# A graph attention layer: the detours of the step loop at other steps, the overflow check inside the loop, the bank ring from another first bank

## The chip, the cores and the metric

One Trainium2 chip, the same program on its 8 cores, each with one graph of the batch. The metric is the device time of the slowest core in microseconds (us), the median of several executions. The engines are TensorE (PE in the profile, its weight loads PEld), VectorE (DVE), ScalarE (ACT), GpSimd (POOL) and SyncE (SP), which issues most DMAs. A "q" behind an engine's name in a row means its sequencer, the part that fetches instructions, waits and branches.

## The reference, cut to what matters

Per graph there are 1500 nodes with 64 features, 4 heads of 16.

```python
h = relu(layernorm(x))
f_self, f_other, feats = h @ attention_kernel, h @ attention_kernel_2, h @ kernel   # each per head
scores = f_self @ f_other.T                       # 4 heads x 1500 x 1500
masked = leaky_relu(adj * scores, 0.2) / sqrt(16)
attn   = softmax(masked + where(adj == 0, -1e9, 0))
out    = x + relu(attn @ feats + bias)
```

## The kernel before, in words

The 1500 nodes are 12 tiles of 125. The main loop makes 72 **steps**: 3 chunks of 500 destination nodes, in each 12 source tiles (a chunk and a tile are a *unit*), in each 2 pairs of heads. Step i works on one score tile of 125 x 500 for two heads, in two PSUM banks:

- PE writes the *first scores* of step i + 2 (`first_scores`, 2 matmuls with `self_4k`, 4 times the scores s);
- DVE takes relu of them and adds the mask (`relu_mask`, L816 over both banks in one instruction where the two banks lie side by side, else two of L822);
- PE adds the *second scores* (`second_scores`, 2 matmuls with `self_k`) on top, so that the bank holds relu(4s) + s + mask, and ACT takes exp of 0.05 times each bank (0.2 for the leaky relu, 1/4 for the root of 16) (`exps`, L669, two instructions) into `probs`;
- PE sums exp times `feats` into the chunk's accumulator bank (`sum_half`, L1055): each unit has two halves by columns, 4 matmuls each (8 records in the trace), and one half is issued in each step from step 2 on.

PE's order in step i is second(i), first(i + 2), then one half sum. Seven banks of PSUM go round as a ring (`next_bank`, `after`), the eighth is the accumulator; at the end of a chunk the next accumulator is taken out of the ring and DVE transposes the old one (`turn`, L828). `bank_free` makes PE wait for whoever read the bank last.

Some **detours** stand in the loop's first steps (`PE_AT`): the projections of the second and third chunk of source nodes. "hT" turns the normalised input (4 matmuls), "proj" makes the attention projections (2 matmuls), "feats" the features (8 matmuls); ACT reads each result between the two exps of that step (`read_now`). "proj" is parted into a high and a low fp16 half: before, ACT copies it to `proj_sb` (L646), POOL makes `high` (L509) and `low` (L512), and SP spreads both over the partitions with DMAs (`spread`, L417), OTHER ahead of SELF. first_scores(8) waits for OTHER of chunk 1 and first_scores(16) for that of chunk 2.

Ahead of the loop PE makes 13 matmuls on zeros (`WARM`), turns the first 500 nodes (hT 0), and makes four "early" projections (L962). ACT reads each into `high`, DVE adds a correction (`stack`, L792) and makes a copy times 4 (`early_times_4`, L797).

Behind the last sum, PE makes the **overflow check**: `make_norm` (7 matmuls, L988 and L990), ACT sums what exceeds a bound (L652), PE turns it (`turn_top`, L995) and DVE writes `flag` (L858). Each engine loads the flag into a register (`by_flag`, L381) and branches over a long guarded block, the exact path, which these inputs never take (L1098 on PE, L897 on DVE). Beside the check, DVE turns the last accumulator, divides, adds bias and x (`end`), and SP and ACT store the two halves of the last chunk.

```python
            for i in range(STEPS + 2):                    # PE, before
                if i < STEPS:
                    second_scores(i)
                if i in PE_EARLY:
                    prepare(PE_AT[i])
                if i + 2 < STEPS:
                    first_scores(i + 2)
```

## Time and profile before

| | |
|---|---|
| median of 3 runs | 112.12 us (111.88 to 112.22) |
| the profiled execution, its own time | 112.58 us |
| its span, slowest core (core 7) | 110.7 us |
| spans of the 8 cores | 109.3 to 110.7 us |
| PE busy | 98.6 us, 89% of the span |
| DVE busy | 94.8 us, 86% |
| ACT busy | 88.6 us, 80% |
| POOL busy | 65.6 us, 59% |
| PE's granted clock, mean | 0.979 of full |

The span runs from the first to the last instruction of the core; what lies between it and the execution's own time is outside every engine. Busy shares are averages over a head, a loop and a tail with different limits. In the rows, "[0.46 <-DMA x]" is idle time of the engine ahead of the row and what ended it.

### The profile page before, as it was taken

The page shows a single profiled execution, that of the slowest core. Times are in us where ns is not written, and L with a number is a line of the kernel's source. Part 1 is how long each engine was busy: PE and PEld are TensorE (multiplying, and loading weights), DVE is VectorE, ACT ScalarE, POOL GpSimd, SP SyncE. Part 2 cuts the span into 40 slices and gives each one's busy share as a digit, 9 for nine tenths or more (in the row PEclk, how much of TensorE's full clock was granted, in tenths as well). Part 3 has the DMA queues.
Part 4 walks back from the last instruction along what each step waited for, and adds up shares of the span by engine and source line. Part 5 has one row for each costly group of instructions (what it writes and reads, how often), then busy time and mean ns, then how long its engine had stood idle before and what let it go on. Part 6 is the DMA issues. An engine that isn't in the chain of part 4 may idle for free.

```text
span 110.7 us, 2592 instructions; the slowest of 8 cores (109.3 to 110.7 us)
## 1 busy us (share of the span) xinstructions
PE 98.6 (89%) x937; PEld 34.4 (31%) x937; DVE 94.8 (86%) x116; ACT 88.6 (80%) x174; POOL 65.6 (59%) x102
## 2 busy tenths in 40 slices
PE   5989888979999999999999999999999999998200
PEld 2345343332423333333333333333333333333000
DVE  3694999867869999999999999999999999991800
ACT  2529869997879999997899999999889999997200
POOL 6329907970899959989989999982993000000000
PEclk9999999999999999999999999999999999999965
DMA  3999961423733499864072000001001000000020
GB/s 93 204 283 329 327 207 48 96 69 89 312 94 87 94 384 344 292 200 185 0 266 110 0 0 0 6 0 47 3 6 47 0 0 6 0 0 0 3 59 6
DMA packets 4035, 11.90 MB, mean 107 GB/s; under 512 B 818, under 2 KB 2546, under 8 KB 4018
## 3 DMA queue, kind: packets, MB, share of 16 engines
q1 hardware_dynamic: 3714, 11.40, 31.8%
q10 hardware_dynamic: 304, 0.30, 1.2%
q8 instruction: 8, 0.13, 0.5%
q14 instruction: 9, 0.07, 0.2%
HBM read 10.27 MB, written 0.39 MB: 96 GB/s over the span
## 4 chain that ended last, share of the span: by engine, by line
PE 64%; POOL 9%; DMA 9%; DVE 5%; issue 3%; ACT 3%; SPq 2%; ACTq 1%; DVEq 0%; POOLq 0%
PE ring_ps L1016 32%; PE ring_ps L1055 31%; DMA w_sb<-w 5%; DMA other_k<-low 3%; POOL high L509 3%; DVE ring_ps L816 2%; SPq L417 2%; POOL mask L525 2%; ACT probs L669 1%; ACT proj_sb L646 1%; POOL low L512 1%; POOL w_low L480 1%; DVE turned L828 1%; PE ring_ps L965 1%; POOL parted L494 1%
## 5 line engine op out<-in xcount | busy, mean ns | idle before, releaser
L669 ACT ACTIVATE probs<-ring_ps 125x500 f32<-125x500 f32 x142 | 76.0, 585 | 7.3 <-PE ring_ps L1016 3.6
L816 DVE SCALAR_TENSOR_TENSOR ring_ps<-ring_ps,mask 125x1000 f32<-125x1000 f32 x63 | 71.5, 1200 | 3.3 <-PE ring_ps L1016 1.7
L1055 PE MATMUL ring_ps<-probs,feats 125*32 125x256 f32 (+1 forms) x576 | 45.1, 386 | 0.5 <-ACT probs L669 0.2
L1016 PE MATMUL ring_ps<-self_k,other_k 64*125 64x500 f16 x144 | 30.6, 422 | 0.7 <-DVE ring_ps L816 0.7
L1016 PE MATMUL ring_ps<-self_4k,other_k 64*125 64x500 f16 x144 | 27.5, 377 | 1.5 <-DVE self_4k L797 0.5
L525 POOL TENSOR_SCALAR mask<-adj_f 125x500 bf16<-125x500 f32 x36 | 21.1, 608 | 2.1 <-DMA adj_f<-adj_t 1.3
L1055 PEld LDWEIGHTS ring_ps<-probs,feats 125*32 125x32 f32 x576 | 11.4, 108 | 25.0 <-issue 14.5
L1016 PEld LDWEIGHTS ring_ps<-self_k,other_k 64*125 64x125 f16 x144 | 9.5, 129 | 29.3 <-DVE ring_ps L816 24.4
L1016 PEld LDWEIGHTS ring_ps<-self_4k,other_k 64*125 64x125 f16 x144 | 10.8, 130 | 4.2 <-ACT probs L669 2.4
L822 DVE SCALAR_TENSOR_TENSOR ring_ps<-ring_ps,mask 125x500 f32<-125x500 f32 x18 | 11.4, 680 | 0.1
L509 POOL TENSOR_SCALAR high<-proj_sb 128x500 f16<-128x500 f32 x2 | 3.0, 1484 | 6.6 <-ACT proj_sb L646 6.6
L1063 PE MATMUL ring_ps<-warm 128*128 128x512 bf16 x13 | 5.7, 632 | 1.2 <-DVE warm L861 1.2
L555 POOL TENSOR_TENSOR norm_sq<-clipped 128x500 bf16<-128x500 f16 x6 | 6.1, 1019 | 0.5
L571 POOL TENSOR_TENSOR rec<-den,minus_one 128x16 f32<-128x16 f32 x2 | 5.9, 2932 | 0.2
L517 POOL TENSOR_SCALAR self_4k<-self_k 128x1000 f16<-128x1000 f16 x2 | 5.4, 2710 | 0.2
L828 DVE STREAM_TRANSPOSE turned<-ring_ps 128x512 f32<-128x512 f32 x3 | 2.1, 708 | 2.6 <-PE ring_ps L1055 2.6
L552 POOL TENSOR_SCALAR clipped<-high 128x500 f16<-128x500 f16 x6 | 3.6, 603 | 0.5
L962 PE MATMUL ring_ps<-hT,w_sb 128*128 128x500 f32 x8 | 3.6, 591 | 0.3 <-ACT hT L626 0.3
L1063 PEld LDWEIGHTS ring_ps<-warm 128*128 128x128 bf16 x13 | 1.8, 144 | 4.3 <-issue 3.0
L687 ACT ACT_TABLE_LOAD x1 | 1.3, 1283 | 2.0 <-issue 2.0
L477 POOL TENSOR_SCALAR w_kept<-w_sb 128x192 f32<-128x192 f32 x1 | 0.5, 497 | 3.7 <-DMA w_sb<-w 3.7
L792 DVE SCALAR_TENSOR_TENSOR self_k<-high,minus_low,ring_ps 128x500 f16<-128x500 f16 x2 | 1.5, 728 | 1.4 <-ACT high L633 1.4
(100 smaller groups left out, 60.6 us busy)
## 6 DMA issues: line engine op xcount, KB each, us to landing
adj_f<-adj_t SPq DMA_DIRECT2D x9, 1000.0 KB, 7.0
x_sp<-x_spans SPq DMA_DIRECT2D x1, 384.0 KB, 14.1
x_sb<-x SPq DMA_DIRECT2D x1, 256.0 KB, 4.1
out<-res SPq DMA_DIRECT2D x2, 128.0 KB, 1.7
other_k<-high SPq DMA_DIRECT2D x4, 62.5 KB, 2.0
other_k<-low SPq DMA_DIRECT2D x4, 62.5 KB, 2.0
self_k<-high SPq DMA_DIRECT2D x4, 62.5 KB, 2.6
self_k<-low SPq DMA_DIRECT2D x4, 62.5 KB, 2.4
```

Of the source, the lines that this page charges most:

```text
L509: nc.gpsimd.tensor_scalar(high[:, BLOCKS + k - 1, :], proj_sb[:, k - 1, :], 1.0, None, ALU.mult)\
L517: nc.gpsimd.tensor_scalar(self_4k[:, k, :, :], self_k[:, k, :, :], 4.0, None, ALU.mult)\
L525: nc.gpsimd.tensor_scalar(mask[:, u, :], adj_f[0:P, g % ADJ_RING, CN * m:CN * m + CN], -1.0, MASK, ALU.add, ALU.mult).then_inc(mask_made, 1)
L552: nc.gpsimd.tensor_scalar(clipped[:, :], high[:, n, :], CLIP, -CLIP, ALU.min, ALU.max)\
L555: nc.gpsimd.tensor_tensor(norm_sq[:, n, :], clipped[:, :], clipped[:, :], ALU.mult)\
L571: nc.gpsimd.tensor_tensor(rec[:, c, :], den[:, c, :], minus_one[:, :], ALU.pow).then_inc(den_g, 1)
L669: nc.scalar.activation(probs[:, i % RING, hh, :], bank_of(("score", i, hh))[0:P, 0:CN], ACT.Exp, scale=EXP_SCALE).then_inc(exp_made, 1)
L816: ins = nc.vector.scalar_tensor_tensor(both, both, 0.0, mask[:, i // PAIRS, :].unsqueeze(1).to_broadcast([P, 2, CN]), ALU.max, ALU.add)
L822: ins = nc.vector.scalar_tensor_tensor(one, one, 0.0, mask[:, i // PAIRS, :], ALU.max, ALU.add)
L1016: ins = mm(bank_of(("score", i, hh))[0:P, 0:CN], other_k[rows(hh), m // JT, pr, tile(m % JT)], moving[rows(hh), c, pr, :], start=first, st ...
L1055: ins = mm(acc_of(c)[32 * h:32 * h + OC, part], feats[:, m, h, :], probs[:, (PAIRS * u + pr) % RING, hh, part], start=m == 0 and half == 0 ...
L1063: mm(acc_of(n % CHUNKS), warm[:, 0:128], warm[:, :], start=True, stop=True)
```

## The change

- **Order of the detours.** hT of chunk 2 goes from step 6 to 4, proj from 8 to 7; all detours now stand behind the first scores (`PE_EARLY` is gone). ACT reads a detour behind both exps of its step (`ACT_AT`), not between them.
- **Banks.** The ring is started from another first bank, so that the head's uses follow it; a detour in the loop takes `next_bank` itself, the bank that the first scores of the next step use, where it took the one two further on.
- **proj.** ACT makes `high` itself. For chunk 1, DVE makes `low` out of PSUM behind relu_mask(2) (`take_low`); the bank is free only then, and feats of step 1 uses that bank. For chunk 2 ACT makes `high` and `proj_sb`, POOL makes `low`.
- **Head.** One warm matmul fewer; ACT's table load for Exp stands ahead of reading hT; `stack` writes `self_4k` at once, and the two copies (`quarter_self`) come behind relu_mask(0); DVE's `var_e` of chunk 2 goes to ACT; POOL's order of masks and normalisation changes.
- **The overflow check.** norm goes to step 51 on PE, its reading behind exps(52) on ACT, top to step 54, the flag behind relu_mask(56) on DVE. The flag is loaded ahead of the last turn on DVE, ahead of the last store on ACT and SP, and right behind the last sum on PE. The branches stay the last thing.
- `probs` has 8 buffers for 6. Half sums: one in each step from 2 on, as before (`NO_SUM`, `TWO_SUMS` are empty).

```diff
-RING = 6
+RING = 8
...
-PE_AT = {0: ("proj", 1), 1: ("feats", 1), 6: ("hT", 2), 8: ("proj", 2), 10: ("feats", 2)}
-PE_EARLY = (6, 8, 10)
-LATE_PROJ_AT = 5
+PE_AT = {0: ("proj", 1), 1: ("feats", 1), 4: ("hT", 2), 7: ("proj", 2), 10: ("feats", 2), 51: ("norm",), 54: ("top",)}
+ACT_AT = {**{i: PE_AT[i] for i in (0, 1, 4, 7, 10)}, 52: ("norm",)}
+DVE_AT = {2: ("proj", 1), 56: ("top",)}
+NO_SUM, TWO_SUMS = (), ()
+LATE_PROJ_AT, LATE_TIMES_4_AT = 11, {13: 1, 19: 2}
...
-SUM_LAG, TURN_LAG = 2, 3
-WARM, WARM_HT = 13, 2
+WARM, WARM_HT = 12, 2
 FIRST_BANK = 5
-OTHER_BANK = {("hT", 0): 0, ("early", 0): 1, ("early", 1): 2, ("early", 2): 3, ("early", 3): 4, ("feats", 0): 7,
-              ("hT", 1): 4, ("proj", 1): 7, ("feats", 1): 7}
+IN_FRONT = (("hT", 0), None, ("early", 0), ("early", 1), ("early", 2), ("early", 3), ("hT", 1))
+OTHER_BANK = {use: (FIRST_BANK + n) % (BANKS - 1) for n, use in enumerate(IN_FRONT)}
+OTHER_BANK.update({("feats", 0): BANKS - 1, ("proj", 1): BANKS - 1, ("feats", 1): BANKS - 1})
...
-        USES = [("hT", 0), ("hT", 1)] + [PE_AT[i] for i in sorted(PE_AT)] + [("norm",), ("top",)]
+        USES = [("hT", 0), ("hT", 1)] + [PE_AT[i] for i in sorted(PE_AT)]
+
+
+        def sums_at(i):
+            return 0 if i < 2 or i in NO_SUM else 2 if i in TWO_SUMS else 1
+
+        SUM_STEP = [i for i in range(STEPS + 8) for _ in range(sums_at(i))][:2 * UNITS]
+        FIRST_SUM = [SUM_STEP[CHUNK_STEPS * c] for c in range(CHUNKS)]
+        TURN_AT = {SUM_STEP[CHUNK_STEPS * (c + 1) - 1] + 2: c for c in range(CHUNKS - 1)}
...
-            IN_ORDER += own + later if i in PE_EARLY else later + own
-            if i % CHUNK_STEPS == SUM_LAG:
-                IN_ORDER.append(("acc", i // CHUNK_STEPS))
-            if i >= CHUNK_STEPS and i % CHUNK_STEPS == TURN_LAG:
-                IN_ORDER.append(("turned", i // CHUNK_STEPS - 1))
-        IN_ORDER += [("norm",), ("top",)]
+            IN_ORDER += later + own
+            if i in FIRST_SUM:
+                IN_ORDER.append(("acc", FIRST_SUM.index(i)))
+            if i in TURN_AT:
+                IN_ORDER.append(("turned", TURN_AT[i]))
...
-                take(use, OTHER_BANK.get(use, after(after(next_bank)) if use in PE_AT.values() else next_bank))
-                if use == ("norm",):
-                    next_bank = after(next_bank)
+                take(use, OTHER_BANK.get(use, next_bank))
...
             elif last[0] == "proj":
-                eng.wait_ge(proj_copied, last[1])
+                if last[1] == 1:
+                    eng.wait_ge(low_made[0], 1)
+                else:
+                    eng.wait_ge(proj_copied, 1)
...
+            go = by_flag(sp)
...
-            go = by_flag(sp)
             all_stored(sp)
...
-            def part_proj(k):
-                pool.wait_ge(proj_copied, k)
-                nc.gpsimd.tensor_scalar(high[:, BLOCKS + k - 1, :], proj_sb[:, k - 1, :], 1.0, None, ALU.mult)\
-                  .then_inc(high_late[k - 1], 1)
-                pool.wait_ge(high_late[k - 1], 1)
-                nc.gpsimd.tensor_tensor(low[:, k - 1, :], proj_sb[:, k - 1, :], high[:, BLOCKS + k - 1, :],
-                                        ALU.subtract).then_inc(low_made[k - 1], 1)
+            def take_low_late():
+                pool.wait_ge(proj_copied, 1)
+                pool.wait_ge(high_late[1], 1)
+                nc.gpsimd.tensor_tensor(low[:, 1, :], proj_sb[:, :], high[:, BLOCKS + 1, :], ALU.subtract)\
+                  .then_inc(low_made[1], 1)
...
+            rstd_of(2)
             make_mask(2)
-            part_proj(1)
-            rstd_of(2)
...
-                    late_times_4(1)
-                if u == 18:
-                    late_times_4(2)
+                if u in LATE_TIMES_4_AT:
+                    late_times_4(LATE_TIMES_4_AT[u])
...
             def read_high(n, bank):
-                nc.scalar.activation(high[:, n, :], bank[:, 0:CN], ACT.Copy).then_inc(high_made, 1)
+                nc.scalar.activation(high[:, n, :], bank[:, 0:CN], ACT.Copy,
+                                     scale=minus_4low[:, :] if EARLY[n][0] == SELF else 1.0).then_inc(high_made, 1)
...
                 elif use[0] == "proj":
+                    k = use[1]
                     act.wait_ge(prep_made, made(use))
-                    nc.scalar.activation(proj_sb[:, use[1] - 1, :], bank_of(use)[:, 0:CN], ACT.Copy)\
-                      .then_inc(proj_copied, 1)
+                    nc.scalar.activation(high[:, BLOCKS + k - 1, :], bank_of(use)[:, 0:CN], ACT.Copy)\
+                      .then_inc(high_late[k - 1], 1)
+                    if k == 2:
+                        nc.scalar.activation(proj_sb[:, :], bank_of(use)[:, 0:CN], ACT.Copy).then_inc(proj_copied, 1)
...
                                              scale=EXP_SCALE).then_inc(exp_made, 1)
-                        if hh == 0:
-                            read_now(i)
...
-            read_hT(0)
             act.wait_ge(table_primed, 1)
             nc.scalar.activation(primed[:, :], eps[0:1, :], ACT.Exp).then_inc(table_primed, 1)
+            read_hT(0)
...
+            nc.scalar.activation(var_e[:, 2 * JT:], var_s[:, 2 * JT:], ACT.Identity, scale=1.0 / F, bias=eps[:, :])\
+              .then_inc(var_late, 1)
             act.wait_ge(taken_off, 1)
...
-            prepare(("norm",))
+                if i in ACT_AT:
+                    prepare(ACT_AT[i])
+            go = by_flag(act)
             act.wait_ge(table_primed, 2)
             act.wait_ge(out_v, 2)
             store(act, len(ENDS) - 1)
-            go = by_flag(act)
...
                 side, pr = EARLY[n]
-                dst = self_k if side == SELF else other_k
                 dve.wait_ge(high_made, n + 1)
-                nc.vector.scalar_tensor_tensor(dst[:, 0, pr, :], high[:, n, :], minus_low[:, side:side + 1],
-                                               bank_of(("early", n))[:, 0:CN], ALU.mult, ALU.add).then_inc(stacked, 1)
-
-            def early_times_4(pr):
+                if side == SELF:
+                    nc.vector.scalar_tensor_tensor(self_4k[:, 0, pr, :], bank_of(("early", n))[:, 0:CN], 4.0,
+                                                   high[:, n, :], ALU.mult, ALU.add).then_inc(stacked, 1)
+                else:
+                    nc.vector.scalar_tensor_tensor(other_k[:, 0, pr, :], high[:, n, :], minus_low[:, side:side + 1],
+                                                   bank_of(("early", n))[:, 0:CN], ALU.mult, ALU.add).then_inc(stacked, 1)
+
+            def quarter_self(pr):
                 dve.wait_ge(stacked, EARLY.index((SELF, pr)) + 1)
-                nc.vector.tensor_scalar(self_4k[:, 0, pr, :], self_k[:, 0, pr, :], 4.0, None, ALU.mult)\
-                  .then_inc(times_4, 1)
+                nc.vector.tensor_scalar(self_k[:, 0, pr, :], self_4k[:, 0, pr, :], 0.25, None, ALU.mult)\
+                  .then_inc(quartered, 1)
...
+            def take_low(k):
+
+                dve.wait_ge(high_late[k - 1], 1)
+                nc.vector.tensor_tensor(low[:, k - 1, :], bank_of(("proj", k))[:, 0:CN], high[:, BLOCKS + k - 1, :],
+                                        ALU.subtract).then_inc(low_made[k - 1], 1)
...
-            early_times_4(0)
             stack(2)
-            early_times_4(1)
-            norm_eps(2)
...
-                if i >= CHUNK_STEPS and i % CHUNK_STEPS == TURN_LAG:
-                    turn(i // CHUNK_STEPS - 1)
+                if i == 0:
+                    quarter_self(0)
+                    quarter_self(1)
+                if i in TURN_AT:
+                    turn(TURN_AT[i])
+                if i in DVE_AT:
+                    prepare(DVE_AT[i])
+            go = by_flag(dve)
             turn(CHUNKS - 1)
...
-            prepare(("top",))
-            go = by_flag(dve)
...
                 pe.wait_ge(relu_v, i + 1)
+                if i < PAIRS:
+                    pe.wait_ge(quartered, i + 1)
                 scores(i, self_k, False).then_inc(second_s, 1)
...
+            for i in range(SUM_STEP[-1] + 1):
                 if i < STEPS:
                     second_scores(i)
-                if i in PE_EARLY:
-                    prepare(PE_AT[i])
                 if i + 2 < STEPS:
                     first_scores(i + 2)
-                if i in PE_AT and i not in PE_EARLY:
+                if i in PE_AT:
                     prepare(PE_AT[i])
-                if i >= 2:
+                while half < 2 * UNITS and SUM_STEP[half] == i:
                     sum_half(half // 2, half % 2)
...
-            prepare(("norm",))
-            prepare(("top",))
             go = by_flag(pe)
```

**PE at steps 51 and 52**, where the check is put. Before, from the first scores of step 53 on (then the half sum, the second scores of step 52, the first scores of step 54, the next half sum):

```order
L1016 MATMUL ring_ps<-self_4k,other_k 125x500 [waits exp_made]
L1016 MATMUL ring_ps<-self_4k,other_k 125x500
L1055 MATMUL ring_ps<-probs,feats 32x244 x4
L1016 MATMUL ring_ps<-self_k,other_k 125x500 [waits relu_v]
L1016 MATMUL ring_ps<-self_k,other_k 125x500
L1016 MATMUL ring_ps<-self_4k,other_k 125x500 [waits exp_made]
L1016 MATMUL ring_ps<-self_4k,other_k 125x500
L1055 MATMUL ring_ps<-probs,feats 32x256 [waits exp_made]
L1055 MATMUL ring_ps<-probs,feats 32x256 x3
```

and now, from the same place on:

```order
L1043 MATMUL ring_ps<-self_4k,other_k 125x500 [waits exp_made]
L1043 MATMUL ring_ps<-self_4k,other_k 125x500
L1015 MATMUL ring_ps<-norm_sq,head_ones 32x500 [waits ones_of_heads,norm_sq_made,ones_made,exp_made]
L1015 MATMUL ring_ps<-norm_sq,head_ones 32x500 x3
L1015 MATMUL ring_ps<-norm_sq,plain_ones 32x500 x2
L1017 MATMUL ring_ps<-w_wrong,huge 32x192 [waits wrong_made]
L1083 MATMUL ring_ps<-probs,feats 32x244 x4
L1043 MATMUL ring_ps<-self_k,other_k 125x500 [waits relu_v]
L1043 MATMUL ring_ps<-self_k,other_k 125x500
L1043 MATMUL ring_ps<-self_4k,other_k 125x500 [waits exp_made,top_a]
L1043 MATMUL ring_ps<-self_4k,other_k 125x500
```

The 7 matmuls of norm stand between the first scores of 53 and the half sum, and the first scores of step 54 wait for `top_a`, ACT's sum over norm.

**DVE at the start of the loop**, before:

```order
L792 SCALAR_TENSOR_TENSOR self_k<-high,minus_low,ring_ps 128x500 [waits high_made,const_v]
L792 SCALAR_TENSOR_TENSOR other_k<-high,minus_low,ring_ps 128x500 [waits high_made]
L797 TENSOR_SCALAR self_4k<-self_k 128x500 [waits stacked]
L792 SCALAR_TENSOR_TENSOR self_k<-high,minus_low,ring_ps 128x500 [waits high_made]
L797 TENSOR_SCALAR self_4k<-self_k 128x500 [waits stacked]
L775 TENSOR_SCALAR var_e<-var_s 125x4 [waits squares]
L816 SCALAR_TENSOR_TENSOR ring_ps<-ring_ps,mask 125x2x500 [waits mask_made,first_s] x4
```

and now, from the first `stack` on:

```order
L803 SCALAR_TENSOR_TENSOR self_4k<-ring_ps,high 128x500 [waits high_made,const_v]
L806 SCALAR_TENSOR_TENSOR other_k<-high,minus_low,ring_ps 128x500 [waits high_made]
L803 SCALAR_TENSOR_TENSOR self_4k<-ring_ps,high 128x500 [waits high_made]
L839 SCALAR_TENSOR_TENSOR ring_ps<-ring_ps,mask 125x2x500 [waits mask_made,first_s]
L811 TENSOR_SCALAR self_k<-self_4k 128x500 [waits stacked] x2
L839 SCALAR_TENSOR_TENSOR ring_ps<-ring_ps,mask 125x2x500 [waits mask_made,first_s] x2
L830 TENSOR_TENSOR low<-ring_ps,high 128x500 [waits high_late_1]
L839 SCALAR_TENSOR_TENSOR ring_ps<-ring_ps,mask 125x2x500 [waits mask_made,first_s]
L845 SCALAR_TENSOR_TENSOR ring_ps<-ring_ps,mask 125x500 [waits mask_made,first_s]
```

The two copies follow relu_mask(0) instead of leading it, `var_e` is gone from here, and `low` stands behind relu_mask(2).

**PE at its end**, before and, in the second block, now:

```order
L1055 MATMUL ring_ps<-probs,feats 32x244 [waits exp_made]
L1055 MATMUL ring_ps<-probs,feats 32x244 x3
L988 MATMUL ring_ps<-norm_sq,head_ones 32x500 [waits norm_sq_made,ones_made,exp_made]
L988 MATMUL ring_ps<-norm_sq,head_ones 32x500 x3
L988 MATMUL ring_ps<-norm_sq,plain_ones 32x500 x2
L990 MATMUL ring_ps<-w_wrong,huge 32x192 [waits wrong_made]
L995 MATMUL ring_ps<-one,top 1x1 [waits top_a,exp_made]
L381 TENSOR_LOAD flag [waits flag_made]
L381 ISA x2
L1098 COMPARE_AND_BRANCH
```

```order
L1083 MATMUL ring_ps<-probs,feats 32x244 [waits exp_made]
L1083 MATMUL ring_ps<-probs,feats 32x244 x3
L394 TENSOR_LOAD flag [waits flag_made]
L394 ISA x2
L1122 COMPARE_AND_BRANCH
```

Norm and top are gone between the last sum and the flag's load; the branch follows the load in both.

## Rows read from the trace of the kernel before

**Rows 1.** Timeline of PE, core 7, 76 to 79 us: start, duration, engine, line

```profile
76.16 0.42 PE L1016 MATMUL ring_ps<-self_k,other_k 64*125 64x500 f16 x2
...
76.73 0.64 PE L1055 MATMUL ring_ps<-probs,feats 125*32 125x256 f32 x8
77.30 0.42 PE L1016 MATMUL ring_ps<-self_k,other_k 64*125 64x500 f16 x2
77.84 0.42 PE L1016 MATMUL ring_ps<-self_4k,other_k 64*125 64x500 f16 x2
...
78.74 0.42 PE L1016 MATMUL ring_ps<-self_k,other_k 64*125 64x500 f16 x2
```

**Rows 2.** Timeline of DVE and ACT, core 7, the same stretch

```profile
76.84 0.70 DVE L828 STREAM_TRANSPOSE turned<-ring_ps 128x512 f32<-128x512 f32 x1
77.47 6.87 DVE L816 SCALAR_TENSOR_TENSOR ring_ps<-ring_ps,mask 125x1000 f32<-125x1000 f32 x6
...
79.21 2.22 ACT L669 ACTIVATE probs<-ring_ps 125x500 f32<-125x500 f32 x4 [0.38 <-PE ring_ps L1016]
```

**Rows 3.** Timeline of all engines, core 7, 0 to 16 us

```profile
1.25 5.73 PE L1063 MATMUL ring_ps<-warm 128*128 128x512 bf16 x13 [1.25 <-DVE warm L861]
...
8.18 1.28 ACT L697 ACT_TABLE_LOAD   x1
...
8.31 3.59 PE L962 MATMUL ring_ps<-hT,w_sb 128*128 128x500 f32 x8 [0.33 <-ACT hT L626]
...
11.56 0.71 DVE L797 TENSOR_SCALAR self_4k<-self_k 128x500 f16<-128x500 f16 x1
...
13.98 4.51 DVE L816 SCALAR_TENSOR_TENSOR ring_ps<-ring_ps,mask 125x1000 f32<-125x1000 f32 x4
...
15.23 0.42 PE L1016 MATMUL ring_ps<-self_k,other_k 64*125 64x500 f16 x2 [0.44 <-DVE ring_ps L816]
```

**Rows 4.** Timeline of all engines, core 7, 17 to 33 us

```profile
17.10 1.49 POOL L509 TENSOR_SCALAR high<-proj_sb 128x500 f16<-128x500 f32 x1 [3.05 <-ACT proj_sb L646]
...
17.65 0.42 PE L1016 MATMUL ring_ps<-self_k,other_k 64*125 64x500 f16 x2
...
18.67 1.14 POOL L512 TENSOR_TENSOR low<-proj_sb,high 128x500 f16<-128x500 f32 x1
...
24.20 0.42 PE L1016 MATMUL ring_ps<-self_4k,other_k 64*125 64x500 f16 x2 [0.46 <-DMA other_k<-low]
...
27.34 0.59 ACT L646 ACTIVATE proj_sb<-ring_ps 128x500 f32<-128x500 f32 x1
...
32.65 0.42 PE L1016 MATMUL ring_ps<-self_k,other_k 64*125 64x500 f16 x2 [0.22 <-DVE ring_ps L816]
```

**Rows 5.** Timeline of all engines, core 7, behind the last sum

```profile
102.40 0.42 PE L988 MATMUL ring_ps<-norm_sq,head_ones 128*32 128x500 bf16 x4
...
102.67 0.72 DVE L828 STREAM_TRANSPOSE turned<-ring_ps 128x512 f32<-128x512 f32 x1 [2.58 <-PE ring_ps L1055]
103.07 0.68 ACT L652 ACTIVATE excess<-ring_ps,minus_safe 128x500 bf16<-128x500 f32 x1 [1.18 <-PE ring_ps L990]
...
103.98 0.19 PE L995 MATMUL ring_ps<-one,top 128*1 128x1 f32 x2 [0.96 <-ACT excess L652]
...
105.17 0.14 DVE L858 TENSOR_SCALAR flag<-ring_ps 1x1 int32<-1x1 f32 x1
```

**Rows 6.** Sequencer instructions by line: duration in ns, first and last start

```profile
L381 PEldq TENSOR_LOAD <-flag x1: 489/489/489, 105.3 to 105.3; - x1
...
L1098 PEldq COMPARE_BRANCH  x1: 4224/4224/4224, 106.2 to 106.2; - x1
...
L85 DVEq DRAIN  x1: 26/26/26, 109.1 to 109.1; - x1
L85 PEldq DRAIN  x1: 37/37/37, 110.5 to 110.5; - x1
```

**Rows 7.** Busy time from 106 us on: six engines, granted clock (0.51), DMA share, GB/s

```profile
106.00:110.70 4.70, 0.00 (x0) 0.00 (x0) 0.00 (x0) 0.00 (x0) 0.00 (x0) 0.51 0.12 33
```

51 lines of the change are left out of this document (28 added, 23 removed).

## The prediction, written before the changed kernel ran

> **What bounds the kernel now.** I read the busy shares first. PE, DVE and ACT are all above 80%, so they settle nothing, and I went to the timeline of one steady step. From 76.16 to 77.30 PE makes second scores, first scores and a half sum without a gap, and its next step starts 1.125 us later on average [rows 1]. DVE's six relus in 6.87 us are 1.13 us each with the last one's end, ACT's four exps in 2.22 us are 1.11 us a step [rows 2]. So PE sets the pace at 1.125 us a step, DVE and ACT are 2% behind it or less: nothing inserted into this loop on any of the three is free. The step across a chunk's end is 77.30 to 78.74, 1.44 us, because DVE's turn of 0.70 us [rows 2] sits between two relus and PE also starts the first scores of 53 late, at 77.84 [rows 1].
>
> Then the two ends. Second(0) starts at 15.23 and waits for DVE [rows 3], second(2) at 17.65 and second(12) at 32.65 [rows 4]. These ten steps are 15.00 us where ten steady ones are 11.25, so the detours and their waits cost 3.75 us; at 24.20 PE waits for the DMA of `low` [rows 4], which POOL only finished at 19.81 after 1.49 us of `high` and 1.14 us of `low` [rows 4]. Behind the last sum DVE turns at 102.67, the flag is written at 105.17 [rows 5], PE loads it at 105.3 (0.49 us), branches at 106.2, and that one branch takes 4.22 us. PE drains at 110.5 as the last engine, DVE at 109.1 [rows 6]. The run thus ends 8.0 us after the last sum (110.7 against 102.67), and 5.4 of these hang on the flag.
>
> **The head, up to second(2).** ACT's table load (8.18, 1.28 us [rows 3]) moves ahead of reading hT, into time in which ACT waits; the warm matmul saves PE at most 5.73 / 13 = 0.44 us [rows 3], and nothing where PE waits for the normalised input. The first early projection is then read at about 9.0 rather than behind the table load at 9.46. On DVE, behind the copy that starts at 11.56 [rows 3] stood a stack, a copy, `var_e` and then relu(0) at 13.98. Now no copy stands ahead of relu(0), and it starts at about 12.0. The two copies (0.64 each back to back, nearest row 0.71 [rows 3]) come behind it, so relu(1) starts at 14.2 and second(1) at 15.4. Second(0) comes at about 14.1 for 15.23: 1.1 us won there. But then a wait is added. The bank of proj(1) is free only when DVE has taken `low`, behind relu(2): relu(1) and relu(2) end at 16.4, `low` takes 0.57 (half a relu of [rows 2]) to 1.14 us (POOL's [rows 4]), I take 0.7, nearest to DVE's copy of the same 500 columns. feats(1), queued on PE ahead of second(2), starts at 17.1 and takes some 0.55. Second(2): 17.7, against 17.65. The 1.1 us are given back. What remains is that `high` comes from ACT at 16.3 and not from POOL at 18.59, and `low` at 17.1 and not at 19.81 [rows 4]; SP's spreads start that much earlier, so that first(8) no longer waits for the DMA.
>
> **Steps 2 to 12.** Each detour now takes the bank that the next step's first scores need, and ACT reads it behind both exps. After second(4): 0.46 us to the exp, 0.96 for two exps, 0.59 for the read (as proj_sb [rows 4]) is 2.0 us, while PE comes to first(7) at 1.6: 0.4 to 0.5 us of stall. At step 7 there are two reads, `high` and proj_sb: 0.7. With the matmuls themselves (0.2 + 0.45 + 0.55, the feats' bank is read in time) that makes 2.4 us, where it was 3.75. Second(12) comes at 17.7 + 11.25 + 2.4 = 31.4, against 32.65: **-1.2 us**. Bounds: 0, if first(7) and first(10) wait a whole exp longer each, and -2.2, if the stalls vanish. POOL has less to do (two `high`, one `low` are gone), masks and `finish` stay ahead; the larger `head_ones` and DVE's minus_4low lie in waits for the input; 8 probs buffers relieve a wait that never ends last.
>
> **The check in the loop.** Let T be second(51), 77.30 in rows 1. First(53) starts at T + 0.54, and norm wants the bank of exp(51, first half), which is done at T + 1.05. Norm keeps PE for about 0.45 (from 102.40 to 103.07 until ACT starts [rows 5]), the half sum 0.57: second(52) at T + 2.1, where it is T + 1.44. Then the expensive part. First(54) takes norm's bank and waits for `top_a`, and ACT makes both exps(52) first: 0.46 to the exp, 0.96 for two, 0.91 from the start of ACT's sum to the matmul that waits for it (103.07 to 103.98 [rows 5]). First(54) starts 2.3 us after second(52), at T + 4.4, not 0.3 after it. Behind it in PE's queue are the half sum and second(53), at T + 5.3 for T + 2.6. DVE has nothing to do either: relu(54) is what it waits for. Some 0.3 us come back, as the late banks at the chunk's end are hidden now. At step 55, first(57) waits for the flag, which stands behind relu(56): relu(54) starts at T + 4.9, three relus and the flag end at T + 8.4, PE would come at 7.9: 0.5 us. Top's matmul on PE is 0.1. Sum: 0.7 + 2.0 - 0.3 + 0.1 + 0.5 = **+3.0 us**. A steady loop with no slack can't win that back. Bounds: +1.6 (if a step of slack absorbed half of the stall) and +3.5.
>
> **The tail.** Norm and top leave PE, and the flag has been ready since step 56. DVE, ACT and SP load it while they wait (DVE waited 2.58 us ahead of its turn [rows 5]). PE loads it right behind the last sum: 0.49 + 0.37 + 4.22 + 0.1 = 5.2 us after the sum it drains. DVE's drain is 2.8 us behind its branch (106.3 to 109.1 [rows 6]); its last relu still ends 2.6 after the sum, so it drains at 5.3. With the barrier, the end lies 5.4 us after the last sum instead of 8.0: **-2.6 us**. Bounds: -1.7, if DVE's fetch takes 0.9 longer, and -3.0, where only the output's store is left.
>
> The branch's 4224 ns [rows 6] are the largest single number here. The Trainium skill (Runtime: NRT & Kernel Launch, section Instruction fetch mechanics) says that a taken branch whose target lies outside the fetched window waits for a DMA fetch; by that, moving the flag removes none of the 4.22 us and only starts them sooner, as in the sum above. By its figure for a compare-and-branch alone (Advanced Engine Details and Errata, Control Flow Timing, about 108 ns; an estimate), the tail would not end on PE at all.
>
> **Sum.** -1.2 + 3.0 - 2.6 = -0.8 us. The profiled execution took 112.58 us for a span of 110.7, so it would be 111.8; that execution lies 0.46 above the median of the runs, 112.12. Against that median I predict **111.3 us**.
>
> **Rivals.**
> - *The check is hidden* (8%). If PE's stall at first(54) were covered, 112.1 - 1.2 - 2.6 = 108.3. Against it: relu, second scores and exp form one loop with 2% of slack, and first(54) is next in line.
> - *The tail hardly moves* (13%). PE's long branch or DVE's might take longer when it is reached while the output's last stores are made, or its target's fetch may be what counts; with half of the 2.6 us gone it is 112.6, within noise to slightly slower. For it: no row shows a branch at that time. Against: PE's and DVE's sequencers ran theirs at the same time as the stores already.
> - *The head wins nothing* (10%). Two stalls of a full step at first(7) and first(10) make second(12) 32.6 again: 112.5.
> - *The array's clock falls in the check's stall* (7%), the case that ends **slower**. PE stands still for about 1.9 us at step 52, after 0.3 us at norm. Before, no stretch of the loop had such a gap; in the tail the granted clock fell to 0.51 from 106 us on [rows 7], when PE had done 0.19 us of work since 103 us [rows 5]. At half clock a step takes up to 2.25 us instead of 1.125: for two to three steps +2.2 to +3.4 us, that is 113.5 to 114.7. It decides if PE's granted clock reads below 1 anywhere between steps 52 and 57. The Trainium skill (TensorE: Matmul & The Clock Gate, Part 1) says that the array is throttled when it has been idle and has to earn its clock again; no run here shows yet whether this gap is long enough.
> - The forecast itself: 62%, 110.3 to 112.3.
>
> **Range and chances.** A measurement of this kernel can tell about 0.3%, 0.34 us. The forecast's own bounds (head 1.1, check 0.9, tail 0.7, seldom all one way) give about 1 us to each side; with the tail's and the head's rivals taken in it is 109.9 to 112.7. Faster by over 0.3% (below 111.78): most of the forecast's 62% and the 8%, 0.64. Within 0.3%: 0.20, the rest of the forecast and some of the tail's and head's rivals. Slower: 0.16, the clock and the rest of these two.
>
> **What would show it.** Second(12) near 31.4 with no wait for the DMA of `low`; second(2) no earlier than before, feats(1) waiting for DVE; a hole of 2 us on PE and DVE behind second(52), ended by ACT's sum, and one of 0.5 us at first(57) ended by DVE's flag; the last sum about 1.7 us later than before; PE's branch again near 4 us, and the end 5.4 us after the last sum. Wrong would be: first(54) not waiting, a span that ends 8 us behind the last sum, or a granted clock below 1 in the loop.

## The result, and the profile after

The changed kernel takes 113.81 us (113.19 to 114.19) where the kernel before takes 112.36: a ratio of 1.013, with a 95% interval of 1.010 to 1.016. It is slower by 1.3%, 1.5 us; 111.3 us had been predicted, with 112.7 as the upper end. Here and below, ratios compare only fast executions, those in which neither die of the chip lags, while the medians are over all executions of a kernel.

The spans and mean granted clocks of the cores, changed kernel, profiled execution (114.19 us):

```profile
core 0: 110.0 us, clock 0.986
core 1: 110.7 us, clock 0.977
core 2: 111.3 us, clock 0.965
core 3: 111.7 us, clock 0.969
core 4: 112.5 us, clock 0.962
core 5: 110.4 us, clock 0.977
core 6: 111.4 us, clock 0.970
core 7: 109.9 us, clock 0.983
```

Two cores end at 110, the others up to 2.6 us later, and the order of the spans is roughly that of the clocks. Before, the eight spans lay within 1.4 us. So I compared core 7, undisturbed, with core 4, the slowest. The timeline of PE on core 7 behind second(51), which is the row at 76.07 (start, duration, engine, line):

```profile
76.07 0.42 PE L1043 MATMUL ring_ps<-self_k,other_k 64*125 64x500 f16 x2
76.61 0.42 PE L1043 MATMUL ring_ps<-self_4k,other_k 64*125 64x500 f16 x2
...
78.12 0.42 PE L1043 MATMUL ring_ps<-self_k,other_k 64*125 64x500 f16 x2
80.36 0.42 PE L1043 MATMUL ring_ps<-self_4k,other_k 64*125 64x500 f16 x2 [1.82 <-ACT excess L668]
...
81.28 0.42 PE L1043 MATMUL ring_ps<-self_k,other_k 64*125 64x500 f16 x2
...
84.39 0.43 PE L1043 MATMUL ring_ps<-self_4k,other_k 64*125 64x500 f16 x2 [0.42 <-DVE flag L883]
...
85.29 0.42 PE L1043 MATMUL ring_ps<-self_k,other_k 64*125 64x500 f16 x2
```

Here the forecast held to a tenth: first(54) at T + 4.29 (4.4 forecast), ended by ACT's sum over norm, second(53) at T + 5.21 (5.3), 0.42 us of wait for the flag at first(57) (0.5). Second(56) comes at T + 9.22. In the kernel before it is T + 6.27 on this core, where second(51) is the row at 77.30 [rows 1] and second(56) is

```profile
83.57 0.42 PE L1016 MATMUL ring_ps<-self_k,other_k 64*125 64x500 f16 x2
```

The check costs the loop 2.95 us (3.0 forecast).

The same stretch on core 4, whose second(51) is at 76.10; its wait at first(54) is also 1.82 us:

```profile
80.39 0.68 PE L1043 MATMUL ring_ps<-self_4k,other_k 64*125 64x500 f16 x2 [1.82 <-ACT excess L668]
81.00 1.08 PE L1083 MATMUL ring_ps<-probs,feats 125*32 125x256 f32 x8
82.01 0.67 PE L1043 MATMUL ring_ps<-self_k,other_k 64*125 64x500 f16 x2
...
87.49 0.42 PE L1043 MATMUL ring_ps<-self_k,other_k 64*125 64x500 f16 x2
```

and the busy time by windows of both cores, core 4 first (PE, PEld, DVE, ACT, POOL, then PE's granted clock):

```profile
80.00:82.00 2.00, 1.61 (x10) 0.38 (x10) 0.89 (x1) 0.34 (x2) 1.83 (x3) 0.50 0.00 0
82.00:84.00 2.00, 2.00 (x16) 0.49 (x12) 1.17 (x2) 1.06 (x2) 0.88 (x2) 0.50 0.00 0
...
86.00:88.00 2.00, 2.00 (x20) 0.71 (x16) 1.34 (x3) 1.11 (x3) 0.00 (x0) 0.81 0.00 0
```

```profile
82.00:84.00 2.00, 1.97 (x24) 0.52 (x17) 2.00 (x3) 1.88 (x4) 0.86 (x2) 1.00 0.03 8
```

In the window from 82 to 84 us, PE shows 16 records at 0.50 of its clock (1.2 of 2.4 GHz) on core 4 and 24 at 1.00 on core 7. A half sum takes 1.08 us instead of 0.64. DVE is busy for 1.17 us of these two and ACT for 1.06, where core 7 has 2.00 and 1.88: PE is the bound there, and they wait for it. Second(56) of core 4 is 11.39 us behind second(51): 2.17 more than on core 7. Over the eight cores that distance reads 9.22, 10.11, 10.61, 10.75, 11.39, 10.15, 10.75, 9.22: six of eight fell, and each lost 0.9 to 2.2 us. All eight had the same 1.82 us of wait. Which core falls, and how far, changes from one execution to the next. In the tail it was seen before [rows 7]; in the loop of the profiled execution before, no core has it. In the twelve executions of the changed kernel, 53 of 96 core spans are 111.0 us or more, and every execution has a core at 111.4 or more.

The head of core 7:

```profile
14.28 0.42 PE L1043 MATMUL ring_ps<-self_k,other_k 64*125 64x500 f16 x2
...
16.44 0.68 DVE L830 TENSOR_TENSOR low<-ring_ps,high 128x500 f16<-128x500 f32 x1
...
17.18 0.24 PE L1001 MATMUL ring_ps<-w_high,hT_late 128*125 128x64 f16 x1 [0.91 <-DVE low L830]
...
17.75 0.43 PE L1043 MATMUL ring_ps<-self_k,other_k 64*125 64x500 f16 x2
...
21.49 0.43 PE L1043 MATMUL ring_ps<-self_k,other_k 64*125 64x500 f16 x2
22.09 0.42 PE L1043 MATMUL ring_ps<-self_4k,other_k 64*125 64x500 f16 x2 [0.18 <-ACT hT_late L641]
...
25.77 0.42 PE L1043 MATMUL ring_ps<-self_k,other_k 64*125 64x500 f16 x2
26.67 0.42 PE L1043 MATMUL ring_ps<-self_4k,other_k 64*125 64x500 f16 x2 [0.48 <-ACT proj_sb L663]
...
31.54 0.42 PE L1043 MATMUL ring_ps<-self_k,other_k 64*125 64x500 f16 x2
```

Second(0) at 14.28, second(2) at 17.75 behind feats(1), which waited 0.91 us for DVE's `low`, second(12) at 31.54. These answer to 15.23, 17.65 and 32.65 [rows 3, 4]; the wait for the DMA of `low` is gone.

The end of core 7: the row of the last sums, which ends at 104.34, and below it sequencer rows, as in [rows 6]:

```profile
103.29 1.05 PE L1083 MATMUL ring_ps<-probs,feats 125*32 125x256 f32 x16 [0.23 <-ACT probs L685]
...
L1122 PEldq COMPARE_BRANCH  x1: 3529/3529/3529, 104.5 to 104.5; - x1
L87 PEldq DRAIN  x1: 38/38/38, 108.1 to 108.1; - x1
L87 DVEq DRAIN  x1: 27/27/27, 109.4 to 109.4; - x1
L87 SPq DRAIN  x1: 7/7/7, 109.7 to 109.7; - x1
```

PE is no longer last: it drains 1.6 us ahead of SP, which waits for the output's stores, and 1.3 ahead of DVE. The span ends 5.6 us after the last sum, where it was 8.1 on this core (from 102.61 to 110.75).

### The profile page after: what moved, and what is told of

It reads as the page before. It is cut to its first block, busy times and chain, and to the rows that moved or that the text cites. A ratio compares the mean times of both kernels' runs of the same rounds, so it can differ in the third digit from the quotient of the medians.

```text
span 112.5 us, 2594 instructions; the slowest of 8 cores (109.9 to 112.5 us)
## 1 busy us (share of the span) xinstructions
PE 99.2 (88%) x936; PEld 33.8 (30%) x936; DVE 95.3 (85%) x117; ACT 88.9 (79%) x176; POOL 61.8 (55%) x101
## 4 chain that ended last, share of the span: by engine, by line
PE 75%; ACT 12%; DVE 4%; DMA 3%; issue 2%; ACTq 0%
PE ring_ps L1043 36%; PE ring_ps L1083 35%; ACT probs L681 4%; DMA x_sb<-x 3%; ACT high L645 2%; ACT L706 1%; PE ring_ps L988 1%; ACT high L660 1%; ACT hT_late L641 1%; PE ring_ps L999 1%; PE ring_ps L1001 1%; DVE turned L851 1%; ACT squared L691 1%; DVE low L830 1%; ACT excess L668 1%
## 5 line engine op out<-in xcount | busy, mean ns | idle before, releaser
L1083 PE MATMUL ring_ps<-probs,feats 125*32 125x256 f32 (+1 forms) x576 | 46.6, 396 | 0.3 <-ACT probs L685 0.2
L1043 PE MATMUL ring_ps<-self_k,other_k 64*125 64x500 f16 x144 | 31.3, 432 | 0.0
L1043 PE MATMUL ring_ps<-self_4k,other_k 64*125 64x500 f16 x144 | 28.3, 388 | 2.8 <-ACT excess L668 1.8
L845 DVE SCALAR_TENSOR_TENSOR ring_ps<-ring_ps,mask 125x500 f32<-125x500 f32 x18 | 11.4, 682 | 0.2 <-PE ring_ps L1043 0.2
L1091 PE MATMUL ring_ps<-warm 128*128 128x512 bf16 x12 | 4.5, 556 | 1.2 <-DVE warm L886 1.2
L488 POOL TENSOR_TENSOR rstd<-var_e,half_neg 125x4 f32<-125x4 f32 x2 | 2.2, 1094 | 1.7 <-DVE var_e L786 1.7
L527 POOL TENSOR_TENSOR low<-proj_sb,high 128x500 f16<-128x500 f32 x1 | 1.1, 1138 | 3.4 <-ACT proj_sb L663 3.4
L583 POOL TENSOR_SCALAR den<-turned 128x16 f32<-128x16 f32 x2 | 0.5, 262 | 4.2 <-DVE turned L851 4.1
```

What stands on the lines that cost most here:

```text
L845: ins = nc.vector.scalar_tensor_tensor(one, one, 0.0, mask[:, i // PAIRS, :], ALU.max, ALU.add)
L1043: ins = mm(bank_of(("score", i, hh))[0:P, 0:CN], other_k[rows(hh), m // JT, pr, tile(m % JT)], moving[rows(hh), c, pr, :], start=first, st ...
L1083: ins = mm(acc_of(c)[32 * h:32 * h + OC, part], feats[:, m, h, :], probs[:, (PAIRS * u + pr) % RING, hh, part], start=m == 0 and half == 0 ...
L1091: mm(acc_of(n % CHUNKS), warm[:, 0:128], warm[:, :], start=True, stop=True)
```

## The experiments

**1. The clock apart from the wait.** `warm_in_stall` is the changed kernel, with PE kept at work while it waits:

```diff
                 if i + 2 < STEPS:
+                    if i == 52:
+                        pe.wait_ge(exp_made, 104)
+                        for n in range(7):
+                            mm(bank_of(("score", 51, 1))[:, :], warm[:, 0:128], warm[:, :], start=True, stop=True)
                     first_scores(i + 2)
```

> The changed kernel, with 7 matmuls on zeros (128x512, bf16) put on PE between the second scores of step 52 and the first scores of step 54, into a free bank, so that PE works through most of its 1.8 us wait. The chain of waits (ACT's sum over norm, relu(54)) is untouched. Theory A (the wait costs what I forecast, and on top of it PE's clock falls because PE stood still): the granted clock stays full on all 8 cores, second(56) comes 9.2 us after second(51) on every core instead of 9.2 to 11.4, spans 109.9 to 110.4, time 111.6 to 112.1. Rival B (the clock falls from something else, such as many engines starting again at once, or work on zeros does not hold it): the falls to 0.5 stay, time 113.5 to 114. Rival C (the excess is no matter of the clock): the clock row changes and the time stays at 113.8.

Measured: 112.68 us, ratio to before 1.001 (0.998 to 1.005). Timeline of PE, core 4:

```profile
78.14 0.42 PE L1043 MATMUL ring_ps<-self_k,other_k 64*125 64x500 f16 x2
78.50 1.69 PE L1117 MATMUL ring_ps<-warm 128*128 128x512 bf16 x7
80.38 0.42 PE L1043 MATMUL ring_ps<-self_4k,other_k 64*125 64x500 f16 x2 [0.20 <-ACT excess L668]
```

First(54) starts where it did, second(56) is 9.22 us behind second(51) on all eight cores, and on none does the clock fall there. One core of the eight fell elsewhere, in the head; the last section shows it. Theory A holds at the check, B and C fall; its time was too low by 0.6, for a reason that experiment 3 shows. From 1.013 to 1.001 of before: the clock costs 1.2% of the run, 1.3 us (with the two intervals, 0.8 to 1.9), and 7 matmuls that compute nothing give it back. Of the 96 core spans in its twelve executions 6 are 111.0 us or more, for 53 of the changed kernel.

`warm_half` is the same with `range(3)`.

> The changed kernel with 3 instead of 7 matmuls on zeros in the wait at first(54): PE stands still for about 1.2 us there instead of 1.82 (6 of 8 cores fell in the changed kernel, 4 of 8 in check_alone) and of nothing (no core fell in warm_in_stall). Theory A (a fall needs PE's standing still, and becomes likelier with it): 1 to 4 of 8 cores fall, median between warm_in_stall's 112.7 and the changed kernel's 113.8. Rival (any 1 us of standing still at this place is enough): 5 or more cores, 113.5 to 114. Rival (the first microsecond does not matter at all): none, 112.7.

Measured: 112.51 us, ratio 1.003 (1.000 to 1.006). PE stands still for 1.06 to 1.07 us, on core 4 ahead of

```profile
79.99 0.42 PE L1043 MATMUL ring_ps<-self_4k,other_k 64*125 64x500 f16 x2 [1.06 <-ACT excess L668]
```

and none of eight cores fell. My theory had 1 to 4 falls; the second rival describes it. One profile can't tell "never" from "rarely", but the spans can say more: in its ten executions, 2 of 80 are 111.0 us or more (111.9 and 112.3), no larger a share than in `warm_in_stall`. Where these two lost their time no trace shows.

**2. The check alone, on the old head.** `check_alone` is the kernel before with the lines below; the flag's load on SP moves likewise, and norm and top take the ring's next bank.

```diff
-PE_AT = {0: ("proj", 1), 1: ("feats", 1), 6: ("hT", 2), 8: ("proj", 2), 10: ("feats", 2)}
+PE_AT = {0: ("proj", 1), 1: ("feats", 1), 6: ("hT", 2), 8: ("proj", 2), 10: ("feats", 2), 51: ("norm",), 54: ("top",)}
...
-            prepare(("norm",))
+                if i == 52:
+                    prepare(("norm",))
+            go = by_flag(act)
...
+                if i == 56:
+                    prepare(("top",))
+            go = by_flag(dve)
             turn(CHUNKS - 1)
```

> The kernel before with the check's move alone: norm at step 51, its sum behind exps(52), top at 54, the flag behind relu(56), in the next bank of the ring, and the flag's loads early as in the change. Head, detours and probs buffers as before. Theory A (stall 3.0, tail -2.3 to -2.6, clock fall of 0.9 to 2.2 us on the slowest core): second(56) 9.2 us after second(51) where the clock holds and 10.1 to 11.4 where it falls, behind the last sum 5.4 to 6.0 us instead of 7.7 to 8.2; 1.5 to 2.8 us slower than before, 113.9 to 115. Rival (the falls come from the other order in the head or the larger probs ring): no fall, time within 0.6 us of before.

Measured: 114.73 us, ratio 1.023 (1.019 to 1.027). Its cores:

```profile
core 0: 112.8 us, clock 0.969
core 1: 109.9 us, clock 0.985
...
core 3: 112.6 us, clock 0.971
core 4: 112.4 us, clock 0.962
...
core 6: 112.3 us, clock 0.972
core 7: 109.9 us, clock 0.985
```

Cores 0, 3, 4 and 6 fell in the loop (second(56) 10.6 to 11.4 us behind second(51)), the other four not (9.22). The falls belong to the check's place, not to the new head or the `probs` ring, which are both as before here. `check_filled` adds the 7 matmuls:

> check_alone (the kernel before with only the check's move) with the 7 matmuls on zeros in the wait at first(54). It measures stall and tail by themselves, on the old head: +2.95 us for the stall, -2.2 us for the tail by the mean over the cores. Theory (these two and the clock are all there is): no core falls, 0.5 to 0.9 us slower than before, 112.7 to 113.1, where check_alone had 114.7. Rival (check_alone's excess is something else): above 113.8.

Measured: 113.16 us, ratio 1.009 (1.005 to 1.012), no core falls. That is a second reading of the clock's price, with the old head: from 1.023 to 1.009, 1.4% or 1.6 us. The wait and the tail together cost 0.8 us by the traces (2.95 - 2.19) and 1.0 by the ratio; the theory's upper end was 113.1.

**3. The head alone.** `head_alone` is the changed kernel with norm, top and the flag's loads back in their old places:

```diff
-PE_AT = {0: ("proj", 1), 1: ("feats", 1), 4: ("hT", 2), 7: ("proj", 2), 10: ("feats", 2), 51: ("norm",), 54: ("top",)}
+PE_AT = {0: ("proj", 1), 1: ("feats", 1), 4: ("hT", 2), 7: ("proj", 2), 10: ("feats", 2)}
...
+            prepare(("norm",))
+            prepare(("top",))
             go = by_flag(pe)
```

> The changed kernel with the overflow check back behind the last sum and the flag's loads back in their old places: the head and the detours alone. By the forecast second(51) comes at 75.6 to 76.2 us on the cores, where it is 76.0 to 77.4 before; steps 51 to 71 as before (second(56) 6.27 us after second(51)); the tail 7.7 to 8.2 us. Theory A (the head is worth what core 7 showed): 1.2 us faster than before, 111.1. Rival (the head's gain is mostly the lucky choice of the slowest core: by the mean over cores second(51) moved only 0.7 us): 0.5 to 0.9 us faster, 111.4 to 111.8. No clock fall in the loop by either.

Measured: 111.41 us, ratio 0.995 (0.992 to 0.998): 0.6 us, half of the forecast's 1.2. The rival holds, and 1.2 lies outside the interval. Core 7 was the slowest core of the profiled execution, and one reason was that its head was late. That was chance: with the same head, core 7 has second(51) at 76.07 in `check_alone` and at 76.22 in `check_filled`, where it was 77.30. Over the eight cores second(51) starts at 76.02 to 77.40 before (mean 76.68; core 7 77.30) and at 75.63 to 76.17 in the changed kernel (mean 75.95): 0.73. The means of all profiles with full clock in the head agree: 76.57 to 76.68 in the three with the old head, 75.91 to 76.05 in four with the new. By the latest of the eight cores the step is 0.5 to 1.2 us (77.28 to 77.40, and 76.17 to 76.78). The tail shows the same. From the end of the last sum to the end it is 7.66 to 8.20 before (mean 7.92; core 7 8.14) and 5.55 to 6.06 after (mean 5.73): 2.19, where core 7 shows 2.55.

**4. The wait itself.** `read_at_51` changes one number: ACT sums over norm behind exps(51).

```diff
-ACT_AT = {**{i: PE_AT[i] for i in (0, 1, 4, 7, 10)}, 52: ("norm",)}
+ACT_AT = {**{i: PE_AT[i] for i in (0, 1, 4, 7, 10)}, 51: ("norm",)}
```

> The changed kernel, but ACT sums over norm behind exps(51) instead of exps(52): norm's bank is free about 2 us earlier. Theory A: the wait at first(54) shrinks from 1.8 us to about 0.1 to 0.4, second(56) comes 7.2 to 7.5 us after second(51) (9.2 now, 6.27 before the change), no clock fall on any core; spans 108.0 to 108.7, time 109.9 to 110.6, faster than both kernels. Rival (the wait only moves: ACT is now late for exps(52) and the steps behind it): second(56) still 8.5 us or more after second(51), and time 111.2 or more; if the clock also falls, 112 or more.

Measured: 110.89 us, ratio 0.989 (0.986 to 0.992). The profiled execution took 112.56 us, because its core 0 fell in the head (last section), so I read another core. Timeline of PE, core 1, second(51) at 76.00:

```profile
78.05 0.42 PE L1043 MATMUL ring_ps<-self_k,other_k 64*125 64x500 f16 x2
78.58 0.42 PE L1043 MATMUL ring_ps<-self_4k,other_k 64*125 64x500 f16 x2
...
82.61 0.42 PE L1043 MATMUL ring_ps<-self_4k,other_k 64*125 64x500 f16 x2 [0.42 <-DVE flag L883]
...
83.52 0.42 PE L1043 MATMUL ring_ps<-self_k,other_k 64*125 64x500 f16 x2
```

First(54) starts 0.53 us after second(52) instead of 2.24; second(56) is 7.52 us behind second(51) on every core, and no clock falls behind step 12. One step's difference in when a bank is read is worth 2.7 us by the ratios and 2.9 by the medians: 1.7 of it is wait (9.22 - 7.52), and the rest is near the clock's 1.3.

`flag_sooner` goes on from there: `top` ahead of first(56) on PE, in the bank after the two of first(56), the flag behind relu(55).

```diff
-DVE_AT = {2: ("proj", 1), 56: ("top",)}
+DVE_AT = {2: ("proj", 1), 55: ("top",)}
+PE_EARLY = (54,)
...
                     second_scores(i)
+                if i in PE_EARLY:
+                    prepare(PE_AT[i])
                 if i + 2 < STEPS:
```

> read_at_51 with the last wait of the check taken out: top's matmul stands ahead of the first scores of 56 (in the bank one further on in the ring), and DVE writes the flag behind relu(55) instead of relu(56). read_at_51 has 0.42 us of wait on PE at first(57) in every core. Theory: that wait is the flag's, and goes; second(60) comes 11.6 to 11.8 us after second(51) instead of 12.02 (10.77 before the change); time 0.2 to 0.4 us below read_at_51's 110.9. Rival (DVE's flag between relu(55) and relu(56) costs the loop as much as the wait did): second(60) still 12.0, time the same as read_at_51.

Measured: 110.56 us, ratio 0.985 (0.982 to 0.988). Second(60) comes 11.74 us behind second(51), 0.28 sooner, as expected.

`norm_45` is the changed kernel with the check at steps 45 (norm and ACT's sum), 47 (top, ahead of first(49)) and 48 (flag).

> The changed kernel with the check moved out of the chunk's end: norm on PE at step 45, its sum on ACT behind exps(45), top at 47 ahead of the first scores of 49, the flag behind relu(48). At step 45 the ring holds seven banks, not six, so norm waits for an exp that is long done. Theory A (what the check costs in a loop without slack is its own work, 0.45 us of PE or 0.6 of ACT, and the rest of read_at_51's 1.25 us comes from the chunk's end and the flag): from second(44) to second(60) it takes 18.9 to 19.2 us; read_at_51 has 19.9, the kernel before 18.65; time 109.9 to 110.6. Rival (norm shares PE, ACT and the loop's latency as at 51): 19.9 again, 110.9. No clock fall by either.

Measured: 110.62 us, ratio 0.986 (0.983 to 0.989). From second(44) to second(60) it takes 19.84 us; before 18.66, `flag_sooner` 19.62. My theory failed. The chunk's end is no bad place for norm; the check costs 0.2 us less there than in the steady loop. That PE starts the first scores of 53 late there anyway [rows 1] would explain it, but that was not tried. Timeline of PE and ACT at step 45, core 7:

```profile
70.94 0.68 ACT L669 ACTIVATE excess<-ring_ps,minus_safe 128x500 bf16<-128x500 f32 x1
71.03 0.42 PE L1044 MATMUL ring_ps<-self_k,other_k 64*125 64x500 f16 x2
...
71.60 1.07 ACT L682 ACTIVATE probs<-ring_ps 125x500 f32<-125x500 f32 x2
71.77 0.43 PE L1044 MATMUL ring_ps<-self_4k,other_k 64*125 64x500 f16 x2 [0.31 <-ACT excess L669]
```

Norm's own 0.4 us on PE, the wait behind ACT's sum and the late exps add up to about 1 us (0.96 and 1.18) at both places.

**5. The two waits of the head.** `feats_at_2` is `read_at_51` with feats(1) at step 2 in the ring's next bank:

```diff
-PE_AT = {0: ("proj", 1), 1: ("feats", 1), 4: ("hT", 2), 7: ("proj", 2), 10: ("feats", 2), 51: ("norm",), 54: ("top",)}
+PE_AT = {0: ("proj", 1), 2: ("feats", 1), 4: ("hT", 2), 7: ("proj", 2), 10: ("feats", 2), 51: ("norm",), 54: ("top",)}
-ACT_AT = {**{i: PE_AT[i] for i in (0, 1, 4, 7, 10)}, 51: ("norm",)}
+ACT_AT = {**{i: PE_AT[i] for i in (0, 2, 4, 7, 10)}, 51: ("norm",)}
-OTHER_BANK.update({("feats", 0): BANKS - 1, ("proj", 1): BANKS - 1, ("feats", 1): BANKS - 1})
+OTHER_BANK.update({("feats", 0): BANKS - 1, ("proj", 1): BANKS - 1})
```

> read_at_51 with feats(1) at step 2 in the ring's next bank instead of step 1 in the bank from which DVE takes low. In the changed kernel and all its variants PE waits 0.91 us there (at 16 us) on all 8 cores, and on 3 of the 24 cores profiled with that head the clock fell near it (to 0.5 from 15.4 or 17.7 us), which made second(12) 1.2 to 2.6 us later. Theory A (that wait is what gave the head's gain back): second(2) comes 0.6 to 0.9 us earlier, at 16.4 to 17.1, second(12) at 30.4 to 31.1 where it is 31.0 to 31.9; time 0.4 to 0.9 below read_at_51, 110.0 to 110.5. Rival (the first sum, which now waits for low, or relu(3), late behind low on DVE, takes its place): second(12) unchanged, time 110.9.

(Two cores of the 32 profiled with that head by then had fallen there, not three of 24, and one of them ahead of that wait.) Measured: 110.38 us, ratio 0.984 (0.982 to 0.986). From second(0) to second(2) it takes 2.16 to 2.26 us instead of 3.48, but from there to second(12) 14.7 instead of 13.79, because feats(1) now lies in that stretch. The net is 0.3 to 0.4 us. Most of the 0.91 us at feats(1) comes back further on: on core 7, first(4) now starts 0.60 us behind second(2) (16.61 and 16.01, ended by ACT's exps), for 0.27 in the changed kernel. The time lies in the theory's range, but second(12), at 30.76 to 31.74, is later than its 30.4 to 31.1: it called the wait by itself what gave the gain back, and that held for less than half.

`proj_first` is `flag_sooner`, with ACT copying proj(2) to `proj_sb` first, which frees the bank, and making `high` out of `proj_sb`.

```diff
+                    source = bank_of(use)[:, 0:CN]
+                    if k == 2:
+                        nc.scalar.activation(proj_sb[:, :], source, ACT.Copy).then_inc(proj_copied, 1)
+                        act.wait_ge(proj_copied, 1)
+                        source = proj_sb[:, :]
-                    nc.scalar.activation(high[:, BLOCKS + k - 1, :], bank_of(use)[:, 0:CN], ACT.Copy)\
-                      .then_inc(high_late[k - 1], 1)
-                    if k == 2:
-                        nc.scalar.activation(proj_sb[:, :], bank_of(use)[:, 0:CN], ACT.Copy).then_inc(proj_copied, 1)
+                    nc.scalar.activation(high[:, BLOCKS + k - 1, :], source, ACT.Copy).then_inc(high_late[k - 1], 1)
```

> flag_sooner with ACT's two reads at step 7 changed: it copies the bank to proj_sb first, which sets the bank free, and makes high from proj_sb. In every variant of the changed kernel PE waits 0.48 us at about 25.8 us, at first(10), for the bank of proj(2), which was free only behind both reads. Theory: that wait is the second read; it goes, and second(12) comes 13.3 to 13.4 us after second(2) instead of 13.79; time 0.3 to 0.5 below flag_sooner's 110.6. Rival (ACT's 0.6 us for the second read delay exps(8) and come back to PE through the probs or the scores): 13.7 or more, 110.6.

Measured: 110.21 us, ratio 0.984 (0.980 to 0.988). Second(12) comes 13.39 us behind second(2) on every core, for 13.79; the 0.48 us wait is gone from all cores. In the kernel's time the step down from `flag_sooner` is 0.35 us by the medians and 0.15% by the ratios, within their intervals; the 0.40 us are read from the traces.

`both_moves` (`norm_45` with feats(1) at step 2) and `best` (`flag_sooner` with feats(1) at step 2 and proj_sb first):

> norm_45 and feats_at_2's head together, to see whether a version beats both kernels by as much as the parts say. If both theories hold: 109.2 to 109.9 us, 2.2 to 2.8% below before. If only one does: 110.0 to 110.6.

> flag_sooner with feats(1) at step 2 and proj_sb first. From the parts: 110.56 - 0.4 (proj_sb first) - 0.3 (second(12) 0.3 us earlier with feats at 2): 109.7 to 110.2, 1.7 to 2.2% below before. If the proj part fails: 110.2 to 110.4.

Measured: `both_moves` 110.35 us, ratio 0.985 (0.982 to 0.987), outside the 109.2 to 109.9 for both theories and within the 110.0 to 110.6 for one, since norm at 45 brings nothing. `best` 109.61 us, ratio 0.976 (0.973 to 0.980): 2.4% below the kernel before, 4.2 us below the changed one, and 0.1 below the range expected of the parts.

## Why the prediction was wrong, by its steps

- **The step that failed: the array's clock in the check's stall**, which stood among the rivals with 7%. Its condition came true, as worded: PE's granted clock read 0.50 between steps 52 and 57. I held a gap of this length unlikely to be enough, with no row for or against but the tail's, where PE had stood nearly still for 3 us. I also judged it as for one core; the time is that of the slowest of eight. Its price was forecast at 2.2 to 3.4 us, two to three steps of 2.25 us; a step at half clock took 1.99 us (82.01 to 84.00 on core 4), the fallen cores lost 0.9 to 2.2, and experiment 1 puts it at 1.3 us of the kernel's time. That 113.81 lies in this rival's 113.5 to 114.7 is luck in part: its price was 0.9 to 2.1 us too high, and the head and tail in the sum under it were 1.0 us too good. The Trainium skill (TensorE: Matmul & The Clock Gate, Part 1) says that an idle array is throttled and has to earn its clock again; by that rule, this trace and `warm_in_stall` agree; the last section has a fall with no such idle time ahead of it.
- **The head, -1.2 us: its mechanisms right, its size wrong.** Second(12) at 31.54 for 31.4, second(2) at 17.75 for 17.7, `low` late as said, the detours' stretch 13.79 us for 13.7. The two stalls are right too when read from start to start: the step with first(7) takes 1.51 us and the one with first(10) 1.83, for 1.125 in the steady loop, so they cost 0.39 (0.4 to 0.5 forecast) and 0.70 (0.7); the 0.18 and 0.48 in the rows are only the part in which PE shows no work at all. But the kernel gained 0.6 us, because the sum started from the slowest core's own rows.
- **The check in the loop, +3.0 us:** right, 2.95 on every core that kept its clock.
- **The tail, -2.6 us:** 2.55 on core 7, 2.19 by the mean: the same error of choosing the core. The prediction also had PE and DVE tie for the last place; PE's branch took 3.5 us instead of 4.2, and SP's wait for the stores and DVE end the run. The branch on PE takes 3.33 to 3.75 us over the eight cores, where it was 3.71 to 4.23, so moving the flag started it sooner and did not remove it. The Trainium skill (Runtime: NRT & Kernel Launch, section Instruction fetch mechanics) says that a taken branch with a target outside the fetched window waits for a fetch. The trace agrees that the branch stays long; what it waits for no run here shows. The Trainium skill (Advanced Engine Details and Errata, Control Flow Timing) gives about 108 ns for a compare-and-branch. By the trace this one takes over thirty times that.
- **The sum.** With measured sizes, -0.6 + 2.95 - 2.2 = +0.15 us, and `warm_in_stall` is 1.001 of before, 0.15 us. With the clock's 1.3 us it is +1.5, as measured. The forecast's -0.8 was thus wrong by 1.3 for the clock and by 1.0 for the head and tail of the slowest core; without the clock the result would have been "no change", which the prediction gave 20%.

## What to carry to other kernels

A change that makes TensorE stand still (1.8 us here) in a loop that it bounds can have two prices: the wait, which the timeline gives, and half clock behind it, on some cores and not others; with eight cores the slowest pays. Fill such a wait, or shorten it: ask who reads the bank, and whether it can be read a step sooner. And where the time is that of the slowest core, don't read a change's worth from that core's rows alone, as they hold the chance of one execution as well. The mean of the cores gave 0.73 us for this head, where the kernel gained 0.6 (0.2 to 0.9); the slowest core's rows gave 1.2.
